# Decoder layer on eight cores: sequence 2's last attention output moved into the cross attention, fc loaded earlier, another opening and another order of the expert weights

## What was changed

- Opening: the first half of sequence 1's tokens is normalised and transposed before the second is; all transposes go to six banks (those of scores and of turned probabilities) in place of two; query and key projections alternate by contraction chunk; sequence 2's tokens are normalised after the first low parts of queries and keys, and transposed after the first two value tiles; `wq` and `wk` are loaded before the identity, `bv` after the first bias.
- Hand-over: sequence 2's last chunk is weighed, transposed, scaled, added and normalised in the cross attention's steps 0 to 9; the first layer norm of sequence 1 comes at steps 15 and 17 of the last chunk and not at 17 and 18, its transposes at 21 and not at 28; four of its eight query features are left to step 0 of the cross attention. `fc` and its bias are loaded at the end of self-attention, and split from step 1 on, not from step 3.
- Experts: the first 16 quads of `f1` go are loaded at the start of the stage, into the `y` area, and those loaded during the cross attention are 16 to 31 (0 to 15 before); `f2` pairs follow during dispatch; the outer layer's first half trails the inner layer by three sets, not one.
- Combination: column blocks of 256, 128 and 128, not 256 and 256; ScalarE copies a sum out of PSUM and GpSimd adds it to the tokens, for all but five sums of the last block, which VectorE adds.

The core of the diff:

```diff
-    STATS_AT, NORM_AT, TURN_AT, QUERIES_AT = (17, 32), (18, 33), 28, 30
-    LAST_OUTPUTS_AT = (13, 29)
+    LAST_WEIGH_AT, LAST_OUTPUT_AT = (7, 8), 11
+    STATS_AT, NORM_AT, TURN_AT, QUERIES_AT = 15, 17, 21, 22
...
-    WARM_UP = 32
+    BIAS_FIRST = 3
+    WARM_UP, WARM_AGAIN = 36, 10
...
-        if r in WEIGH_AT and 0 < cc <= CHUNKS:
+        if r in WEIGH_AT and 0 < cc < CHUNKS - 1:
...
+        if n - LAST in LAST_WEIGH_AT:
+            j = LAST_WEIGH_AT.index(n - LAST) * T // 2
+            yield ("w", CHUNKS - 2), range(j, j + T // 2)
...
-        if n - LAST in LAST_OUTPUTS_AT:
-            yield ("o", CHUNKS - 2 + LAST_OUTPUTS_AT.index(n - LAST)), range(T)
-        if 0 <= n - LAST - QUERIES_AT < PAIRS:
+        if n - LAST == LAST_OUTPUT_AT:
+            yield ("o", CHUNKS - 2), range(T)
+        if 0 <= n - LAST - QUERIES_AT < BY_BANK:
...
+        ps_x = ps_s + ps_t
...
-            sp.dma_start(ident[:], ident_in).then_inc(ident_loaded, 16)
...
+            sp.dma_start(ident[:], ident_in).then_inc(ident_loaded, 16)
...
-            sp.dma_start(bv[:], w["bv"].partition_broadcast(P)).then_inc(wv_loaded, 16)
...
+            sp.dma_start(bv[:], w["bv"].partition_broadcast(P)).then_inc(bv_loaded, 16)
+            for h in range(1, BIAS_FIRST):
+                load_bias(h)
             stack_up(0)
-            for h in range(1, BIASES):
+            for h in range(BIAS_FIRST, BIASES):
...
+            for kind in "qk":
+                sp.wait_ge(m_full, use_of[kind, CHUNKS - 1] + 1)
+            sp.dma_start(cross.fc[:], w["fc"].rearrange("(r p) n -> p r n", p=P)).then_inc(cross.fc_loaded, 16)
+            sp.dma_start(cross.fcb[:], w["fcb"].partition_broadcast(P)).then_inc(cross.fcb_loaded, 16)
...
+            deviation(0, 0, 0, T // 2)
+            deviation(0, 0, T // 2, T)
...
-            def turn_tokens(b):
-                pe.wait_ge(normed, T * (b + 1))
+            def turn_tokens(b, ts):
+                pe.wait_ge(normed, T * b + ts[-1] + 1)
                 for k in range(C):
-                    bank = misc(use_of["x", b, k])
-                    for t in range(T):
-                        tr = nc.tensor.transpose(bank[:, t * P:(t + 1) * P], xn[:, b, t, k * P:(k + 1) * P], ident[:])
-                    tr.then_inc(m_full, 1)
-            def tokens_turned(b):
-                for k in (C - 2, C - 1):
-                    freed(pe, use_of["x", b, k])
+                    i = b * C + k
+                    if i >= len(ps_x) and ts[0] == 0:
+                        pe.wait_ge(x_low, i - len(ps_x) + 1)
+                    for t in ts:
+                        tr = nc.tensor.transpose(ps_x[i % len(ps_x)][:, t * P:(t + 1) * P],
+                                                 xn[:, b, t, k * P:(k + 1) * P], ident[:])
+                    if ts[-1] == T - 1:
+                        tr.then_inc(x_turned, 1)
...
+                    if cc < B:
+                        pe.wait_ge(x_low, b * C + k + 1)
...
+                    if b == 0 and t == 0:
+                        pe.wait_ge(wv_low, k + 1)
...
+            def keep_warm(times):
+                for _ in range(times):
+                    nc.tensor.matmul(ps_m[0][:, 0:2 * P], blank[:, 0:P], blank[:], start=True, stop=True)
...
-            turn_tokens(0)
-            project("q", 0, range(C))
-            project("k", 0, range(C))
-            for b in range(1, B):
-                turn_tokens(b)
+            turn_tokens(0, range(T // 2))
+            keep_warm(WARM_AGAIN)
+            turn_tokens(0, range(T // 2, T))
+            for k in range(C):
+                project("q", 0, range(k, k + 1))
+                project("k", 0, range(k, k + 1))
             for t in range(V_FIRST):
                 values(0, t, range(C))
+            for b in range(1, B):
+                turn_tokens(b, range(T))
             for n in range(AHEAD):
...
-            statistics(0, 0)
-            normalise(0, 0, xn)
+                    i = b * C + k
+                    dve.wait_ge(x_high, i + 1)
+                    nc.vector.tensor_tensor(xT_low[:, b, k, :], ps_x[i % len(ps_x)][:], xT_high[:, b, k, :].bitcast(F32),
+                                            ALU.subtract).then_inc(x_low, 1)
+            early, later = range(T // 2), range(T // 2, T)
+            statistics(0, 0, early)
+            spread(0, 0, early)
+            statistics(0, 0, later[:1])
+            normalise(0, 0, xn, early)
+            statistics(0, 0, later[1:])
+            spread(0, 0, later)
+            normalise(0, 0, xn, later)
             low_tokens(0)
             for b in range(1, B):
                 statistics(b, b)
-                normalise(b, b, xn)
+                spread(b, b)
             low_part("q", 0)
             low_part("k", 0)
             for b in range(1, B):
-                low_tokens(b)
+                normalise(b, b, xn)
             for t in range(V_FIRST):
                 take_values(0, t)
+            for b in range(1, B):
+                low_tokens(b)
...
-                if n - LAST in STATS_AT:
-                    b = STATS_AT.index(n - LAST)
-                    dve.wait_ge(x_added, CHUNKS - B + b + 1)
-                    statistics(B + b, b)
-                if n - LAST in NORM_AT:
-                    b = NORM_AT.index(n - LAST)
-                    normalise(B + b, b, cross.xn)
+                if n - LAST == STATS_AT:
+                    dve.wait_ge(x_added, CHUNKS - 1)
+                    statistics(B, 0)
+                    spread(B, 0)
+                if n - LAST == NORM_AT:
+                    normalise(B, 0, cross.xn)
+            dve.wait_ge(exp_done, STEPS)
+            nc.vector.reciprocal(rtotal[:, CHUNKS - 1], total[:, CHUNKS - 1]).then_inc(rtotal_ready, 1)
...
-    FC_PIECES, FC_AT = 4, 3
+    FC_PIECES, FC_AT = 4, 1
+    O_AT = 3
+    LAST_STATS_AT, LAST_NORM_AT, X_AT = O_AT + 3, O_AT + 5, O_AT + 6
+    Z_AT = {X_AT + 2: (0,), X_AT + 3: (1, 2), X_AT + 4: (3,), X_AT + 5: (4, 5), X_AT + 6: (6,), X_AT + 7: (7,)}
...
-        for b in range(1, B):
-            at = n - (b - 1) * T * C
-            if 0 <= at < C:
-                yield "x", b, at
-            if 2 <= at < 2 + PAIRS:
-                yield "z", b, at - 2
+        if n == 0:
+            for r in range(BY_BANK, PAIRS):
+                yield "z", 0, r
+        if n < 2:
+            yield "last",
+        if n == O_AT:
+            yield "o",
+        if n in (X_AT, X_AT + 1):
+            for k in range((n - X_AT) * C // 2, (n - X_AT + 1) * C // 2):
+                yield "x", LAST_B, k
...
+        for r in Z_AT.get(n, ()):
+            yield "z", LAST_B, r
...
-                sp.dma_start(experts.f1_more[:, q], w["f1"][experts.F1_FIRST + q]).then_inc(f_loaded, 16)
+                sp.dma_start(experts.f1_more[:, q], w["f1"][experts.F1_MORE_AT + q]).then_inc(f_loaded, 16)
...
-                sp.dma_start(experts.f1_first[:, q], w["f1"][q]).then_inc(f_loaded, 16)
+                sp.dma_start(experts.f1_first[:, q], w["f1"][experts.F1_FIRST_AT + q]).then_inc(f_loaded, 16)
...
+                if n == O_AT + 1:
+                    pool.wait_ge(last_scaled, 1)
+                    nc.gpsimd.tensor_tensor(last_part, last_part, cross.o[:], ALU.add).then_inc(last_added, 1)
+                if n == LAST_STATS_AT:
+                    deviation(0)
...
+            def weigh_last(js):
+                bank = shared(("last",)) if js[0] == 0 else ps_m[use_of["last",] % SHARED]
+                for j in js:
+                    for a in range(G):
+                        f = ((C - 1) * G + a) * DK
+                        mm = nc.tensor.matmul(bank[a * DK:(a + 1) * DK, :], xn[:, LAST_B, j, f:f + DK],
+                                              cross.last_probs[a][:, j, :], start=(j == 0), stop=(j == T - 1))
+                if js[-1] == T - 1:
+                    mm.then_inc(m_full, 1)
+            def turn_last_output():
+                bank = shared(("o",))
+                pe.wait_ge(last_copied, 1)
+                for t in range(T):
+                    tr = nc.tensor.transpose(bank[:, t * P:(t + 1) * P], cross.oT[:, t * P:(t + 1) * P], ident[:])
+                tr.then_inc(m_full, 1)
...
+            def scale_last_output():
+                bank, free = filled(dve, ("o",))
+                nc.vector.tensor_tensor(
+                    cross.o[:].rearrange("p t (a d) -> p t a d", d=DK),
+                    bank[:].rearrange("p (t a d) -> p t a d", t=T, d=DK),
+                    cross.last_rtotal.unsqueeze(3).to_broadcast([P, T, G, DK]), ALU.mult).then_inc(free, 1)
+                freed(dve, use_of["o",])
+                dve.sem_inc(last_scaled, 1)
+            def last_statistics():
+                dve.wait_ge(last_added, 1)
+                for t in range(T):
+                    nc.vector.bn_stats(stats[:, t, :], x[:, LAST_B, t, :]).then_inc(s_stats, 1)
+                spread(0)
...
+                if n == LAST_NORM_AT:
```

(139 more changed lines are left out.)

230 lines of the change are left out of this document (115 added, 115 removed).

## The program it belongs to

```python
x = x + attn(layernorm(x))              # 16 heads of 32, relative bias before the softmax
x = x + xattn(ctx, ctx, layernorm(x))   # feature map exp(+z), exp(-z) with z = x_h @ fm_w.T + fm_b;
                                        # softmax over 120 keys, then out @ fc_w.T + fc_b
x = x + ffn(layernorm(x))               # top token of each group of 32, for each of 32 experts x 4 sets

# ffn
logits = einsum('bgtd,des->bgtes', grouped, controller) + tie
perm = (logits == max(logits, axis=-3))
dispatched = einsum('bgtd,bgtes->bgesd', grouped, perm)
inner = relu(einsum('bgesd,desf->bgesf', dispatched, f1) + bias)
intermediate = einsum('bgesf,esfd->bgesd', inner, f2)
out = einsum('bgesd,bgtes->bgtd', intermediate, perm)
```

## Where the time went without the edit

| | before |
|---|---|
| time, median of 3 runs | 502.21 us (500.66 to 503.83) |
| the profiled execution, its own time | 502.85 us |
| its span on core 0, the slowest | 501.1 us |
| spans of the eight cores | 491.6 to 501.1 us |
| mean granted TensorE clock of the cores | 0.938 to 0.954 |
| TensorE busy (matmul) | 435.7 us, 87% |
| VectorE, ScalarE, GpSimd busy | 302.4, 288.1, 89.4 us |
| DMA queue 1, share of 16 engines | 39.1% |

### One profiled run, no edit

How to read it: one execution, slowest core, us unless ns; L and a number is a source line. 1 busy time by engine, 2 the same in 40 slices (tenths; PEclk the granted TensorE clock), 3 DMA queues, 4 the chain that set the end, 5 groups by cost and what they waited for, 6 DMA issues and landing times. The chain is left out here.

```text
span 501.1 us, 9296 instructions; the slowest of 8 cores (491.6 to 501.1 us)
## 1 busy us (share of the span) xinstructions
PE 435.7 (87%) x3288; PEld 314.1 (63%) x3288; DVE 302.4 (60%) x644; ACT 288.1 (58%) x790; POOL 89.4 (18%) x89
## 2 busy tenths in 40 slices
PE   4759999989998999999885799999999588988864
PEld 3538888666665657595432367777776455877621
DVE  3674558777867687778556635666733747011496
ACT  2422639779777786888556746666651345333540
POOL 1330100012102011010223522443530531000000
PEclk9768899999999999999998789999999979979988
DMA  8528840767186537420016090400000022892204
GB/s 219 138 64 188 221 99 0 170 189 168 39 184 180 125 70 210 106 64 3 0 20 194 9 287 1 169 2 2 2 0 1 21 85 84 219 352 77 72 27 143
DMA packets 33117, 52.66 MB, mean 105 GB/s; under 512 B 5311, under 2 KB 12607, under 8 KB 33071
## 3 DMA queue, kind: packets, MB, share of 16 engines
q1 hardware_dynamic: 33071, 52.06, 39.1%
HBM read 33.17 MB, written 2.10 MB: 70 GB/s over the span
## 5 line engine op out<-in xcount | busy, mean ns | idle before, releaser
L620 ACT ACTIVATE sa_prob<-sa_prob,sa_top 128x512 f32<-128x512 f32 x128 | 92.1, 721 | 50.0 <-DVE sa_top L532 48.9
L532 DVE CUSTOM_DVE_ANT_0 sa_prob<-sa_ps_s,sa_bias 128x512 f32<-128x512 f32 x128 | 85.5, 686 | 22.9 <-PE sa_ps_s L344 12.3
L354 PEld LDWEIGHTS sa_ps_t<-shared_ident,sa_prob 128*128 128x128 f32 x512 | 59.9, 140 | 37.3 <-ACT sa_prob L620 26.8
L354 PE MATMUL sa_ps_t<-shared_ident,sa_prob 128*128 128x128 f32 x512 | 78.1, 276 | 2.7 <-ACT shared_y L470 2.5
L344 PE MATMUL sa_ps_s<-sa_stack 128*128 128x512 f32 x128 | 60.7, 476 | 1.3 <-DVE sa_top L532 1.3
L935 PE MATMUL ca_ps_f<-ca_fc_split,ca_oT 128*128 128x512 f32 x192 | 53.8, 418 | 1.2 <-DVE tokens L1029 1.2
L470 DVE COPY shared_y<-sa_ps_t 128x512 f32<-128x512 f32 x62 | 42.7, 689 | 18.5 <-PE sa_ps_t L354 18.3
L1084 ACT ACTIVATE ca_prob<-ca_ps_s,ca_ntop 128x120 f32<-128x120 f32 x128 | 44.5, 365 | 3.5 <-DVE ca_ntop L1008 3.0
L318 PE MATMUL sa_ps_m<-early_xT_high,sa_w_parts 128*128 128x512 f32 x128 | 40.8, 400 | 5.1 <-DVE sa_split L505 3.6
L841 POOL TENSOR_TENSOR ca_prob<-ca_prob,ca_rtotal 128x480 f32<-128x480 f32 x32 | 34.4, 1079 | 58.3 <-DVE ca_rtotal L1014 58.3
L935 PEld LDWEIGHTS ca_ps_f<-ca_fc_split,ca_oT 128*128 128x128 f32 x192 | 34.6, 192 | 11.8 <-issue 2.7
(11 more groups left out here) (148 smaller groups left out, 769.1 us busy)
## 6 DMA issues: line engine op xcount, KB each, us to landing
sa_stack<-sa_split SPq DMA_DIRECT2D x128, 128.0 KB, 2.4
sa_bias<-in_skewed SPq DMA_DIRECT2D x16, 448.0 KB, 7.8
late_f<-in_f SPq DMA_DIRECT2D x28, 256.0 KB, 5.7
shared_y<-in_f SPq DMA_DIRECT2D x24, 256.0 KB, 5.1
late_f_last<-in_f SPq DMA_DIRECT2D x12, 256.0 KB, 4.5
ca_fc<-in_fc SPq DMA_DIRECT2D x1, 2048.0 KB, 11.9
out<-tokens SPq DMA_DIRECT2D x16, 128.0 KB, 1.9
tokens<-in_x SPq DMA_DIRECT2D x4, 256.0 KB, 4.2
```

What stands on the lines that cost most here:

```text
L354: tr = nc.tensor.transpose(ps_t[m % 3][:, t * P:(t + 1) * P], prob[:, h % PROBS, t, j * P:(j + 1) * P], ident[:])
L532: nc.vector.tensor_tensor_reduce(prob[:, hh % PROBS, t, :], ps_s[n % 3][:], bias[:, h % BIASES, off:off + L], -1.0, -LOWEST, ALU.add, ALU.min,
L620: nc.scalar.activation(tile, tile, ACT.Exp, bias=top[:, n % (2 * T):n % (2 * T) + 1], scale=-1.0, accum_out=total[:, cc, t, a:a + 1]).then ...
```

## A guess before measuring

TensorE is busy 436 of 501 us but waits for other engines where the change acts; opening 7 to 8, hand-over 9 to 10, experts 3 and end 4 sum to 24 saved, 478 us, taken as 480.0, range 471 to 491.

## Measured

Run time went down by 2.5%.

| | before | after |
|---|---|---|
| time, median | 502.08 us (4 runs, 500.66 to 503.83) | 489.51 us (4 runs, 489.25 to 490.47) |
| ratio to before, 95% interval | | 0.9752 (0.9718 to 0.9786) |
| spans of the eight cores | 491.6 to 501.1 us | 480.8 to 487.4 us |
| mean granted clock of the cores | 0.938 to 0.954 | 0.961 to 0.972 |
| TensorE, VectorE, ScalarE, GpSimd busy, slowest core | 435.7, 302.4, 288.1, 89.4 us | 427.0, 296.8, 294.1, 99.2 us |

The kernel is 12.6 us faster. Every core passes the same milestones, so the eight traces of one execution can be cut at them. The table gives the length of each part, the median over the cores; parts before and after end at the same instruction. The medians of the single parts don't add up exactly to the median of the whole.

What follows compares the result with a forecast made beforehand.

Steps and rivals of the forecast that it cites:

- a term of 9 to 10 us: Hand-over from self-attention to cross attention: net saving of 9 to 10 us, from moved TensorE work and a removed fc wait.
- the opening: Start to first scores: normalising sequence 2 later and starting tokens early brings first scores to about 35 us, 7 to 8 saved.
- the inner layer: Experts, 427 to 456 us: first-layer weights loaded during dispatch and the outer layer three sets behind save 3 us.
- the hand-over: 228 to 300 us: work moved from the full first stretch into the second's holes, fc wait gone, net 9 to 10 saved.
- the combination: End of the kernel: VectorE loses four pairs of adds (0.71 us a pair) and ends on shorter ones, 4 us saved.
- about 11 us out and 8 in, where 11 stand idle: Hand-over: last weighing, its output and four feature matmuls leave 228 to 259 us for idle time in 259 to 300 us.
- fc's 4.32 us: Hand-over: the 4.32 us behind ScalarE's wait for fc go away, as fc is already there.
- Its row of 2.05 us: Hand-over: profile row read as two feature matmuls taking 2.05 us, used for the four feature matmuls moved.
- The way to the other side: Clock falls behind 300 us (costs 15), GpSimd's adds stretch VectorE's transposes (costs 9): 504 us; slower by over 1%: 0.02.

## Looking back

### Why the prediction was right in its direction and its range, and where it missed

The forecast was 480 us, 471 to 491, from a sum of 24 us saved; 489.5 us was measured, 12.6 us saved against the 22 forecast. The direction was right. The range held the time near its upper end because it was wide enough to take in a term of 9 to 10 us that came to nothing, not because the terms were right. Of the four terms the opening and the inner layer came as sized (7.4 us for 7 to 8, 3.3 for 3), the hand-over gave nothing and the combination 1.5 for 4.

**The main cause of the measured gain is the opening.** With the new opening alone the kernel took 0.9853 of before (0.982 to 0.9886), which is 7.4 of the 12.6 us. The forecast had 7 to 8 us, from first scores at about 35 us instead of 42.73. They start at 34.3 us in the median of the cores, and nothing behind gives it back. The order was read rightly: the low parts of queries and keys stood behind a normalising of 5.97 us that wasn't needed until later, and TensorE sat idle 5.10 us for them. With the normalising behind them, 5.85 us of the way to the first scores went away (core 0 of before against core 4 of after), and 2.2 us more ahead of it, with the tokens begun in halves. One link was not as the forecast put it: in neither trace did TensorE's first scores wait for the stack transfers. They came straight behind the value matmuls in before and behind the low part of sequence 2's tokens in after. The opening's parts, and the higher granted clock in it, weren't tested one by one. The experts and the combination give the rest, some 5 us: the kernel with opening, experts and combination but the old hand-over took 0.9752.

**The step that failed: "about 11 us out and 8 in, where 11 stand idle", booked with fc's 4.32 us as 9 to 10 us net.** It moved work from the tail of self-attention into the holes ahead of the first fc matmul, and counted nothing behind that matmul. The tail became 5.9 us shorter and the stretch to the first fc matmul 2.75 us shorter, near to what was booked. The stretch behind it became 8.95 us longer: +0.3 us in all. With the old hand-over put back alone the kernel had the ratio 0.9752 to before, and with the new one it has 0.9752, so the hand-over is worth nothing within some 2.5 us.

The forecast left out what a move of sequence 2's last output delays. Sequence 2 can't be turned into features until that output has been added and normalised, and this now happens in the cross attention. So its sixteen transposes and five more of its eight features went from ahead of the first fc matmul to behind it, into a stretch in which TensorE had been busy 98.68 of 100.80 us; there they keep TensorE busy for 10.23 us, where 3.14 us of them stood before. With these transposes and features left out of both kernels, the long stretch fell by 8.1 us with the new hand-over (109.0 to 100.9) and by 2.4 with the old (100.05 to 97.65). So 5.7 of the 8.95 us are this work, and 3.25 stay without it: with the new hand-over TensorE is idle in that stretch for 3.91 us against 1.22 (one core each), 2.0 of it in one wait for ScalarE's exponentials of sequence 2.

The holes weren't free either. In the kernel before, the same transposes and features had cost 3.65 us ahead of the first fc matmul. Leaving them out of both kernels, the hand-over changes the three parts by -5.9, +1.0 and +3.25 us: 1.65 us gained, not 9 to 10. So the exchange of places takes back only 1 to 2 us by itself, and the larger part of the miss is that the work moved into the holes, and the statistics and exponentials that now come late, cost most of what the tail gave. What in the holes costs it is read from the trace and not tested: TensorE's wait of 4.32 us went away, and one of 5.32 us for VectorE, which is busy with the early splits of fc, stands there now.

Its row of 2.05 us was also misread. It is one feature matmul in two records, at a granted clock of 0.50, and not two; at full clock one takes 1.02 us, so four take the 4.1 us that were booked, by luck.

**The early fc was sized about rightly, its cause is open.** The forecast took the early load for 4.32 us, a wait behind ScalarE in the profile before. With the load and the steps of fc's splits both put back, the stretch to the first fc matmul grew by 5.1 us, and the three parts took 17.4, 30.9 and 109.8 us, 158.1 in all against 151.9 before. So without it the hand-over would have cost some 6 us. But in that kernel ScalarE didn't wait for the load; TensorE waited for VectorE's copies and splits, and load and splits weren't put back one at a time.

**The inner layer was sized about rightly, the combination was not.** For the inner layer with its weights loaded during dispatch the forecast had 3 us, and the part from the first inner matmul to the first transpose fell by 3.3; whether by the loads or by the outer layer's later place no run shows. On core 0 the DMA share of that part fell from 0.65 to 0.37, and its granted clock rose from 0.90 to 0.93. For the combination it had 4 us, counted on VectorE: four pairs of adds off it and shorter adds at the end. VectorE did its part, for the last add comes 4.8 us earlier after the first transpose. But the stores of the last eight tiles now become ready faster than SyncE issues them, and it issues the last of them 2.6 us after the last add, where it was 0.03 us before. From the first transpose to the end, 28.5 us became 27.0: 1.5 us, well under half of the forecast. When half of those stores were issued by ScalarE, the 2.6 us became 1.3, but their landing took 0.8 us more. Another part is a wait of 0.81 us for ScalarE's evictions between the two groups of transposes.

**The way to the other side did not happen.** It was a lower clock behind 300 us and transposes stretched by GpSimd's adds. The granted clock rose, from 0.938 to 0.954 in before to 0.961 to 0.972, and in the long stretch of the cross attention it was 0.99 before and 1.00 after. Four transposes took 8.89 us both with and without GpSimd's adds beside them. The Trainium skill, in "SBUF — State Buffer", section "Who interferes with whom", has a VectorE instruction with at most one SBUF input, outside the modes with two ports, not contend with GpSimd. The transposes' unchanged time agrees.

The normalising of four tiles took 5.97 us in before and 4.41 us in after, each beside a GpSimd subtraction, and 1.92 us alone. The same section of the Trainium skill names `tensor_scalar` among the operations that can take the shared ports. These times agree with that.

### What to carry to other kernels

Before booking moved work against an idle stretch, ask what stands in that stretch now and whether the move delays its inputs: a dependence can push other work into a stretch where the same engine is busy all the time. Sum both sides between the same milestones, and sum the stretch behind them too. To see whether one piece of work explains a miss, leave it out of both kernels, not of the new one alone: here the new kernel alone seemed to say that sequence 2's matmuls were all of it, and both together showed them to be 1 to 2 us of it. At the end of a kernel, count the stores with the arithmetic: when the last adds get shorter, results become ready faster than one engine issues their stores.

### What the runs showed of the hardware that wasn't expected

- Work in a stretch with holes isn't free. Sequence 2's transposes and features, left out of a stretch where TensorE was idle 9.8 of 30.1 us, took 9.1 us off TensorE's busy time there (one core) and 3.65 us off the stretch.
- Issuing half of eight 128 KB stores from ScalarE cut the wait between the last add and the last issue from 2.6 to 1.3 us and lengthened the time from the last issue to the end from 2.2 to 3.0 us.
- VectorE's normalising of four 128x512 tiles took 1.92 us alone and 4.41 to 5.97 us beside a GpSimd subtraction; its 128x2048 transposes took 8.89 us for four, beside GpSimd's adds and without them.
